# GpSimd's order, the order of one product and the maxima of y in the blocks that use seven products

## The diff under test

On GpSimd the maximum of the second half of x of a block is taken ahead of the gather for the first half of the block after, not behind it. In product 0 TensorE takes the pairs 0 to 6 for both row tiles t, and then pair 7 for both. Product 3 waits once for all eight pairs of `told`, with one fence matmul where there were eight. VectorE takes `low_c` ahead of the last `low_t`, and the maximum of y in two halves of the columns: one ahead of the last `low_x`, one at the end. Four sums of W2's parts, made once, move to earlier places in block 1.

```diff
@@ -98,7 +98,7 @@
         twos = odd[:, 3 * BB * C:3 * BB * C + P // 2].bitcast(FP16)
         b1t = sb("b1t", [P, HT], FP32)
         st = sb("st", [P, 128], FP32)
-        ymax = sb("ymax", [P, NB * RT], FP32)
+        ymax = sb("ymax", [P, (NB + NS) * RT], FP32)
 
 
 
@@ -434,28 +434,22 @@
                 for h in range(2):
                     all_max_x(2 * i + h)
 
-            def second_sums(s):
-                pass
-
             def seven_step(i, more=True):
                 all_max_x(2 * i)
                 gather(2 * i + 1, columns(i + 2), [1])
+                all_max_x(2 * i + 1)
                 if more:
                     pool.wait_ge(x_split, 2 * i + 1)
                     gather(2 * i + 2, columns(i + 3), [0])
-                all_max_x(2 * i + 1)
 
             pool.wait_ge(x_split, 2)
             gather(2, columns(3))
             all_max_x(2)
+            all_max_x(3)
             pool.wait_ge(x_split, 3)
             gather(4, columns(4), [0])
-            all_max_x(3)
-            pool.wait_ge(t_added, 2)
-            second_sums(0)
             with pool.Fori(2, 1 + NS) as i:
                 seven_step(i)
-                second_sums(i - 1)
             seven_step(1 + NS, more=False)
             with pool.Fori(2 + NS, NB - 2) as i:
                 block_step(i)
@@ -603,18 +597,18 @@
                 nc.tensor.matmul(psH[:, HB - 2, 0:1], T2T[:, 0, 0:P], T2T[:, 0, 0:1], start=True, stop=True)
 
             def seven(s, k, rows, q, weights, bank, first_of_bank=True):
-                for t in range(2):
-                    for p in range(HALF_H):
-                        if k == 0 and t == 0:
-                            pe.wait_ge(raw_split, HALF_H * s + p + 3)
-                        if k == 3 and t == 0:
-                            pe.wait_ge(t_split, HALF_H * s + p + 1)
-                            fence()
-                        at = q * 2 * P + t * P
-                        for a in range(2):
-                            last = nc.tensor.matmul(psM[bank][:, t * HALF_T:(t + 1) * HALF_T], rows[:, a, p, at:at + P],
-                                                    weights[:, p, :], start=(first_of_bank and t == 0 and p == 0 and a == 0),
-                                                    stop=(p == HALF_H - 1 and a == 1), skip_group_check=True)
+
+                order = [(t, p) for t in range(2) for p in range(HALF_H)]
+                if k == 0:
+                    order.sort(key=lambda tp: tp[1] == HALF_H - 1)
+                for t, p in order:
+                    if k == 0 and t == 0:
+                        pe.wait_ge(raw_split, HALF_H * s + p + 3)
+                    at = q * 2 * P + t * P
+                    for a in range(2):
+                        last = nc.tensor.matmul(psM[bank][:, t * HALF_T:(t + 1) * HALF_T], rows[:, a, p, at:at + P],
+                                                weights[:, p, :], start=(first_of_bank and t == 0 and p == 0 and a == 0),
+                                                stop=(p == HALF_H - 1 and a == 1), skip_group_check=True)
                 last.then_inc(m_summed, 1)
 
             def seven_step(i, s):
@@ -625,6 +619,7 @@
                 seven(s, 1, raw, 2, A12, 1)
                 seven(s, 2, raw, 1, wsum[:, 3], 2)
                 pe.wait_ge(m_read, 8 * s + 2)
+                pe.wait_ge(t_split, HALF_H * (s + 1))
                 fence()
                 seven(s, 3, told, 2, wsum[:, 1], 0, False)
                 condition(i + 1, 1)
@@ -1157,12 +1152,12 @@
                 if j == 9:
                     low_x(1, 1)
                     scale_c(link)
-                if j == 11:
+                if j == 3:
                     sum_w2(0, A21, A22, ALU.add, link)
-                if j == 13:
+                if j == 7:
                     sum_w2(2, A21, A11, ALU.subtract, link)
 
-            def block_step(i, rb, tile_y, slot, lk, last_block=False):
+            def block_step(i, rb, tile_y, slot, lk, last_block=False, beside=lambda n: None):
                 scale_h(lk)
                 low_c(i + 1, 0)
                 if not last_block:
@@ -1178,11 +1173,13 @@
                 if not last_block:
                     max_w(2 * i + 1, 1, i + 2)
                     scale_xw(2 * i + 1, 1, lk)
+                beside(0)
                 store_y(rb, 2, tile_y(2))
                 max_y(rb, 2, tile_y(2), slot(2))
                 if not last_block:
                     low_x(2 * i + 1, 1)
                     scale_c(lk)
+                beside(1)
                 store_y(rb, 3, tile_y(3))
                 max_y(rb, 3, tile_y(3), slot(3))
 
@@ -1214,7 +1211,7 @@
                     nc.vector.tensor_tensor(at[:, 3 * HALF_T:], gp[:, p % 2, 3 * HALF_T:],
                                             at[:, 2 * HALF_T:3 * HALF_T], ALU.subtract).then_inc(t_added, 1)
 
-            def seven_step(i, s, rows, slot, lk):
+            def seven_step(i, s, rows, slots, lk):
 
                 def read(k, product, bank, r, n, behind=None):
                     dve.wait_ge(m_summed, 7 * s + product + 1)
@@ -1226,8 +1223,8 @@
                                                    in1=add, op0=ALU.mult, op1=ALU.add).then_inc(m_read, 1)
 
                 read(0, 0, 0, 1, 0)
+                low_c(i + 1, 0)
                 low_t(s, HALF_H - 1)
-                low_c(i + 1, 0)
                 max_w(2 * i, 0, i + 2)
                 read(1, 1, 1, 1, 0, behind=0)
                 scale_xw(2 * i, 0, lk)
@@ -1241,11 +1238,16 @@
                 scale_xw(2 * i + 1, 1, lk)
                 read(5, 5, 1, 0, 0, behind=3)
                 read(6, 5, 1, 0, 1, behind=4)
+
+                def max_of(n, reads):
+                    dve.wait_ge(m_read, 8 * s + 1 + reads)
+                    nc.vector.tensor_reduce(slots[n], rows(None, n), AX.X, ALU.max, apply_absolute_value=True).then_inc(m_maxed, 1)
+
+                max_of(0, 6)
                 low_x(2 * i + 1, 1, xd1)
                 read(7, 6, 0, 1, 1)
                 scale_c(lk)
-                dve.wait_ge(m_read, 8 * s + 9)
-                nc.vector.tensor_reduce(slot, rows(None, None), AX.X, ALU.max, apply_absolute_value=True).then_inc(m_maxed, 1)
+                max_of(1, 8)
 
             def tiles_of(b):
                 return lambda r: y_of(b)[:, r, :], lambda r: ymax[:, RT * b + r:RT * b + r + 1]
@@ -1257,9 +1259,14 @@
             for r in range(RT):
                 max_y(0, r, tile_y(r), slot(r), wait_last=r > 0)
             hidden_step(1, link, beside_second)
-            block_step(1, 1, *tiles_of(1), link)
-            sum_w2(1, wsum[:, 0], A11, ALU.subtract, link)
-            nc.vector.tensor_tensor(wsum[:, 3], A12, wsum[:, 1], ALU.subtract, saturate=False).then_inc(w2_summed, 1)
+
+            def last_sums(n):
+                if n == 0:
+                    sum_w2(1, wsum[:, 0], A11, ALU.subtract, link)
+                else:
+                    nc.vector.tensor_tensor(wsum[:, 3], A12, wsum[:, 1], ALU.subtract, saturate=False).then_inc(w2_summed, 1)
+
+            block_step(1, 1, *tiles_of(1), link, beside=last_sums)
 
             dve.wait_ge(h_split, 2 * HT)
             dve.wait_ge(y_stored, 2 * RT)
@@ -1280,10 +1287,10 @@
             def quarter_of(b):
                 def rows(r, n):
                     if r is None:
-                        return y[:, bass.ds(b, 1), :, :].rearrange("p s r t -> p (s r) t")
+                        return y[:, bass.ds(b, 1), :, n * HALF_T:(n + 1) * HALF_T].rearrange("p s r t -> p (s r) t")
                     return y[:, bass.ds(b, 1), 2 * r:2 * r + 2, n * HALF_T:(n + 1) * HALF_T].rearrange("p s r t -> p (s r) t")
 
-                return rows, ymax[:, bass.ds(b * RT, RT)]
+                return rows, [ymax[:, bass.ds(b * RT + n * (NB - SEVEN[0]) * RT, RT)] for n in range(2)]
 
             hidden_seven(2, 0, link)
             STEPS = 18
@@ -1309,7 +1316,7 @@
             for r in range(RT):
                 store_y(NB - 1 - NS, r, tile_y(r), tile_y(r))
                 max_y(NB - 1 - NS, r, tile_y(r), slot(r))
-            dve.wait_ge(m_maxed, NS)
+            dve.wait_ge(m_maxed, 2 * NS)
             dve.wait_ge(y_maxed, RT * (NB - NS))
             nc.vector.tensor_reduce(ym, ymax[:, :], AX.X, ALU.max).then_inc(ymax_part, 1)
 
```

## The program it belongs to

```python
w = weights[conditions]                      # one 64x64 matrix per batch row
c = einsum('bct,bcd->bdt', x, w)             # x is 128 x 64 x 512
h = gelu(einsum('bsd,hd->bsh', c, ternarize(W1)) + b1)     # 8192 rows, 512 -> 2048
y = einsum('bsd,hd->bsh', h, ternarize(W2)) + b2           # 2048 -> 512
scale = max(abs(y)) / 7 + 1e-8               # one maximum over all of y
out = x + clip(round(y / scale), -7, 7) * scale
```

## Baseline

| | |
|---|---|
| time, median of three | 1017.71 us |
| profiled execution, its own time | 1015.89 us |
| its span | 1014.1 us |
| PE busy | 913.9 us (90%) |
| DVE busy | 687.2 us (68%) |
| ACT busy | 615.4 us (61%) |
| POOL busy | 144.0 us (14%) |

### One profiled run, no edit

How to read it: one execution, slowest core, us unless ns; L and a number is a source line. 1 busy time by engine, 2 the same in 40 slices (tenths; PEclk the granted TensorE clock), 3 DMA queues, 4 the chain that set the end, 5 groups by cost and what they waited for, 6 DMA issues and landing times.

```text
span 1014.1 us, 15923 instructions
## 1 busy us (share of the span) xinstructions
PE 913.9 (90%) x5878; PEld 508.0 (50%) x5878; DVE 687.2 (68%) x1134; ACT 615.4 (61%) x718; POOL 144.0 (14%) x180
## 2 busy tenths in 40 slices
PE   2999999998989989898999999999999999999700
PEld 2544444756748475665748444444444444444300
DVE  7997759779796978779697555545546455423493
ACT  6886837658493857658494655647383655426190
POOL 4400320110203020110301303030110300000000
PEclk9999999999999999999999999999999999999955
DMA  9401121221204030220404012030301210204899
GB/s 342 148 1 43 47 53 42 48 48 39 54 0 93 0 73 20 45 48 2 91 0 90 11 43 52 16 77 1 85 8 41 52 41 0 78 5 159 313 383 387
DMA packets 24333, 78.06 MB, mean 77 GB/s; under 512 B 3952, under 2 KB 4080, under 8 KB 23792
## 3 DMA queue, kind: packets, MB, share of 16 engines
q1 hardware_dynamic: 20032, 73.41, 24.0%
q0 software_dynamic: 3840, 3.94, 1.6%
q10 hardware_dynamic: 432, 0.34, 0.1%
HBM read 60.89 MB, written 16.78 MB: 77 GB/s over the span
## 4 chain that ended last, share of the span: by engine, by line
PE 36%; DVE 27%; issue 25%; ACT 5%; POOL 3%; DMA 2%; DVEq 1%; POOLq 0%; SPq 0%; ACTq 0%
PE ps L499 14%; PE ps L509 11%; PE ps L615 10%; DVE y L1206 5%; DVE wts L1191 5%; DVE y L1201 3%; POOL odd L386 2%; DVE y L1209 2%; ACT y L763 1%; DVE xs L985 1%; ACT y L874 1%; DMA yx<-in_x 1%; DVE wts L940 1%; DVE st L1019 1%; DVE st L1088 1%
## 5 line engine op out<-in xcount | busy, mean ns | idle before, releaser
L499 PE MATMUL ps<-yc,wts 128*128 128x512 f16 x2048 | 445.0, 379 | 1.5 <-ACT g L835 1.5
L499 PEld LDWEIGHTS ps<-yc,wts 128*128 128x128 f16 x2048 | 199.8, 98 | 242.2 <-ACT g L835 2.0
L509 PE MATMUL ps<-wts 128*128 128x512 f16 x896 | 196.0, 379 | 0.4 <-DVE wts L940 0.3
L940 DVE SCALAR_TENSOR_TENSOR wts<-g,st,wts 128x512 f16<-128x512 f32 x144 | 106.6, 751 | 121.1 <-ACT wts L736 120.9
L731 ACT ACTIVATE g<-ps,b1t,st 128x512 f32<-128x512 f32 x144 | 112.0, 778 | 109.1 <-PE ps L499 102.6
L509 PEld LDWEIGHTS ps<-wts 128*128 128x128 f16 x896 | 86.3, 98 | 103.5 <-DVE wts L940 1.4
L386 POOL DMA_INDIRECT odd<-in_L_cond_weights,odd x112 | 116.8, 1043 | 46.6 <-issue 30.2
L736 ACT ACTIVATE wts<-g,st 128x512 f16<-128x512 f32 x144 | 101.7, 712 | 0.0
L835 ACT ACTIVATE g<-ps,b1t,st 128x512 f32<-128x512 f32 x112 | 81.5, 766 | 19.5 <-PE ps L499 11.4
L403 POOL PARTITION_ALL_REDUCE st<-st x32 | 12.5, 392 | 535.4 <-DVE st L962 410.0
L825 ACT ACTIVATE wts<-y,st 128x1024 f16<-128x1024 f32 x56 | 64.3, 1148 | 22.1 <-DVE y L1214 22.1
(11 more groups left out here) (165 smaller groups left out, 868.6 us busy)
## 6 DMA issues: line engine op xcount, KB each, us to landing
yx<-in_x SPq DMA_DIRECT2D x42, 512.0 KB, 6.2
y<-in_x SPq DMA_DIRECT2D x14, 512.0 KB
wts<-in_x SPq DMA_DIRECT2D x10, 512.0 KB, 5.5
out<-wts SPq DMA_DIRECT2D x10, 512.0 KB, 14.1
y<-in_L_ffn_W SPq DMA_DIRECT2D x8, 512.0 KB, 8.6
wts<-in_x SPq DMA_DIRECT2D x4, 1024.0 KB, 5.2
y<-in_L_ffn_W SPq DMA_DIRECT2D x4, 1024.0 KB, 20.3
y<-in_x SPq DMA_DIRECT2D x3, 1024.0 KB, 9.5
```

Source lines behind the costliest of these rows:

```text
L499: last = nc.tensor.matmul(psH[:, j % HB, :], T1T[:, h // HC, k, h % HC * P:(h % HC + 1) * P], csp[:, a, k, :], start=(k == 0 and a == 0), ...
L509: last = nc.tensor.matmul(psY[:, r % 2, :], hsp[:, a, j, r * P:(r + 1) * P], T2T[:, j, :], start=(j == 0 and a == 0), stop=(j == HT - 1 an ...
L940: nc.vector.scalar_tensor_tensor(out=hsp[:, 1, j, :], in0=g[:, j % HB, :], scalar=s_h, in1=hsp[:, 0, j, :], op0=ALU.mult, op1=ALU.subtract ...
```

## Forecast, written ahead of the run

The prediction took TensorE to bound the kernel in the seven-product blocks. It summed 18.9 us of holes, 6.5 us of clock and about 1 us of fences to 26 to 27 us, giving 991 us, range 985 to 1001 us.

## On the chip

Change in run time: -2.4%.

The kernel takes 992.32 us (median of four runs, 992.27 to 992.61) against 1017.37 us before (four runs, 1014.72 to 1018.88): ratio 0.9757, 95% interval 0.9736 to 0.9778, 25 us less. The span of the profiled execution goes from 1014.1 to 990.5 us, the mean granted clock from 0.966 to 0.972.

What follows compares the result with a forecast made beforehand.

Steps and rivals of the forecast that it cites:

- The hole would close in every step: Product 0, ahead of pair 7's low part: 4.6 us of cure exceed the 2.75 us hole; 18.9 us idle gone in all.
- A hole costs clock behind it in four or five steps, 6 to 7 us: Matmuls behind product 0's hole: lower clock costs another 1.5 us in four or five of seven steps, 6 to 7 us.
- Both halves of the cure: Product 0's hole: second row tile's 14 matmuls fill 1.6 us, VectorE's first pair begins about 3 us earlier; together 4.6 us.
- Half of the maximum of y would move into time that VectorE has free, and bring the pairs forward: VectorE ahead of the pairs: half of the 2.29 us reduction moves into free time, helping the first pair begin earlier.
- Fewer fences, 1 us: Product 3 on TensorE: fewer fence matmuls save about 1 us.
- The moved sums lie off the path: Block 1, four sums of W2's parts on VectorE: moving them was said to lie off the path; no gain counted.
- The order of two VectorE operations lies off the path: VectorE's `low_c` ahead of the last `low_t`: said to lie off the path; no gain counted.
- The rival, a later `low_t` that holds product 3: Product 3: last `low_t` 1.3 us late in seven steps, hole staying, would give 1027 us; chance of slower 0.02.

## Afterwards

### Why the prediction was right, and where it missed

The main cause is the order of GpSimd's work. With the maximum of x taken ahead of the gather, and nothing else changed, the kernel took 999.4 us against 1016.0 us: 16.5 of the 25 us. VectorE's wait for that maximum fell from 4.11 to 0.61 us. So its pairs of h tiles began 3.5 us earlier, counted from the first product's begin, and TensorE's hole ahead of the last pair's low part in product 0 went from 2.75 us to 0.43 us with this alone (in the step read) and to nothing with the whole change.

The forecast was 991 us from a gain of 26.4 us: 18.9 us of holes, 6.5 us of clock, 1 us of fences. The median is 992.3 us. In the two traces the gain is 23.6 us, and it is made up otherwise:

- **The hole would close in every step: right.** The idle time ahead of product 0's matmuls went from 18.9 us to 0.0.
- **A hole costs clock behind it in four or five steps, 6 to 7 us: right.** Four of the seven steps of the kernel before have products 0 to 3 in 19.3 to 19.6 us, three in 18.0 to 18.2. Without hole, but with the eight fences, this stretch takes 15.13 us. Over seven steps that is 26.4 us too much. 18.9 us of it are the hole, 1.3 us stand beside it in all seven steps alike (0.18 us each, also where the clock stayed up), and 6.2 us, 1.5 to 1.7 in each of four steps, are clock. Where it fell, the granted clock was 0.59 over 3.6 us, in part at the lower of the two levels, 1.2 GHz; after the change it is 1.00, 2.4 GHz. It isn't the hole's length alone that decides: a hole of 2.3 us cost clock in one step (granted 0.57 behind it), one of 2.9 us did not in the next (50 matmuls in 5.63 us), and one of 2.15 us did not with GpSimd's order alone. The Trainium skill, "TensorE: Matmul & The Clock Gate", section "What's actually happening", says that the clock follows how busy TensorE has lately been, and knows two rates, half and full. The traces agree in so far as in these steps the clock fell only behind stops of TensorE. That the term came out at 6.2 us is in part luck: the kernel before took 1012.7 to 1022.2 us in 13 runs, with a granted clock of 0.972 in the fastest and 0.962 in the slowest, so the loss differs from run to run. The kernel after stays within 0.4 us.
- **Both halves of the cure are needed, 1.6 us from product 0's order and about 3 us from VectorE's earlier pairs: only half right.** With product 0's order alone the hole shrank from 2.75 to 1.22 us, as forecast, but the kernel took 1009.8 us; with it on top of GpSimd's order 999.5 us, no gain at all. What it took from products 0 to 3 (17.4 us alone, 5.0 us on top) came back for the most part or in full in the stretch from the second conditioning to the end of product 6 (12.0 us, 6.4 us).
- **Half of the maximum of y would move into time that VectorE has free, and bring the pairs forward: wrong.** The first pair begins 5.09 us after the first product with GpSimd's order alone, and 5.04 us with the whole change. The first half of the maximum stands ahead of the last `low_x`, which begins about a microsecond later for it (0.64 us before the first product, 1.66 us before it with GpSimd's order alone); VectorE works on without a pause there in both.
- **The term that was left out: a new stop between products 3 and 4.** Products 0 to 3 gave 27.8 us in seven steps (18.9 of hole, 6.2 of clock, 1.3 beside the hole, 1.4 of fences), and the stretch behind them took 5.0 us back, 0.5 to 1.0 us in each step. There VectorE's read of product 3 begins up to a microsecond later than before, and TensorE halts within the conditioning or ahead of product 4. The prediction had counted nothing there, as before the change TensorE did not wait there (the read ended at 432.06 us, the next product's fence began at 432.12 us): the margin was 0.06 us. That the sum still came near is luck, as the 1.3 us, 0.4 us more of fences and 0.8 us outside these stretches stand against it, and the medians differ by 1.4 us more than the traces.
- **What delays the read is open, but it goes with GpSimd's gather.** It isn't the transfer of x: with an eighth of it the DMA share fell from 1.00 to 0.10 and the stop stayed. It isn't the number of fences either. In 47 of the 49 steps of the seven kernels that have the stop, the read begins 0.9 to 1.4 us after the end of the last of the four gathers that run beside product 3. In the second and the fifth step this gather ends some 0.65 us later than in the third, fourth and sixth, and there the stop is longer too (this does not hold for the kernel with product 0's order alone, which has the two exceptions). But the gather alone doesn't make it: in the kernel before it ends at the same place as with GpSimd's order alone (0.07 and 0.06 us after the conditioning's begin in the second step), and the read begins at 0.29 us there and at 1.20 us here. No run took the gather away.
- **Fewer fences, 1 us: near.** They cost 1.4 us in product 3, of which 0.8 us comes back behind it, 0.6 us in all.
- **The moved sums lie off the path: wrong.** With the four sums of W2's parts put back the kernel took 994.3 us for 992.3. They stood ahead of VectorE's first pair of the first seven-product step, ScalarE began 1.7 us later, and a hole of 0.59 us was back in that step. GpSimd's new order cannot help this step: with that order alone it kept a hole of 2.15 us.
- **The order of two VectorE operations lies off the path: probably wrong.** With `low_t` ahead of `low_c` VectorE waits 0.56 us for ScalarE, and the gather and the read of product 3 come 0.4 to 0.7 us later. This order was not run by itself.
- **The rival, a later `low_t` that holds product 3: did not come.** TensorE goes from product 2 to product 3 without a stop.

The 7.2 us between the kernel with both orders (999.5 us) and the kernel after (992.3 us) are in the traces 7.7 us: 0.6 us of fences, 4.0 us of the first step, and 3.1 us from the second conditioning to the end of product 6 in the other six steps. Of the first step's 4.0 us the moved sums are 1.6 us by the run with them put back; another 1.7 us are clock, which fell there in the kernel with both orders alone (64 matmuls in 8.81 us for 7.15). The 3.1 us belong to the halved maximum of y or to `low_c` ahead of `low_t`, which were not run apart. The traces point to the second, by the 0.56 us wait, and show no gain from the first.

### What to carry to other kernels

A queue that serves two customers, here GpSimd with a maximum that is wanted now and a gather that is wanted a step later, should take the urgent one first; the place to see it is a short wait (4 us) of an engine that isn't the bottleneck, if what it then makes feeds the engine that is. A hole in TensorE's work can cost more than its idle time (1.5 to 1.7 us more in four of seven steps here), so read the matmuls behind it as well. And before the gain of a closed hole is added up over all steps, read how wide the margin of the next wait is: here it was 0.06 us, and the stop behind it took a sixth of the gain back.

### What the runs showed of the hardware that was not expected

TensorE can halt in the middle of 32 short matmuls (128x64) that wait for nothing the profile shows: 0.2 to 1.1 us, "issue", in seven-product steps of every kernel but the one before. VectorE's read of the product ahead of them is late as well, by up to 2.1 us (in the first step of the kernel with both orders it began 2.39 us after the conditioning did, before the change 0.29 us). The delay goes with the end of GpSimd's gather beside it, as told above, and why the kernel before is spared is not known. A lower clock can follow several short stops: none was longer than 0.78 us in the first step of the kernel with both orders, and yet the granted clock was 0.65 over the 4 us behind them. It need not: with product 0's order alone the first step had stops of 0.78, 1.14 and 0.67 us, and the granted clock was 1.00 behind them (64 matmuls in 7.15 us).
